# A fused lookup, two-layer CIN and MLP kernel: z products moved from VectorE to GpSimd, sum banks moved back to VectorE

## What was changed

- The z products of steps 2 to 7 are issued by GpSimd, ahead of its sums of parts 0, 1 and 2. Step 1's stay on VectorE.
- Parts 1 and 3 give four banks to each engine instead of five and three; such a part has no merge on GpSimd, and its fold writes to `parts`.
- The three units of a step's fp32 product stand together, behind bank 0 of part 3 (in the first step behind bank 5 of part 2).
- Last step: of four far products GpSimd makes two, from a copy of y0's last columns that VectorE makes; VectorE makes the other two. GpSimd's sums of acc0 and acc1 stand behind its work of a part.

```diff
-TAKES = ("ADAADADA",) * DC
+TAKES = ("ADAADADA", "ADADADAD") * (DC // 2)
-Z_AT = ((0, 1), (0, 6), (1, 4))
-MM_AT = ((0, 7), (1, 5), (2, 0))
+Z_AT = (0, 1, 2)
+MM_AT = (3, 0)
-FIRST_MM_AT = ((2, 2), (2, 5), (2, 7))
-Y0_AT = (3, 1)
+FIRST_MM_AT = (2, 5)
+Y0_AT = (3, 2)
-RELU_AT = (1, 3)
+RELU_AT = (1, 0)
-FAR_AT = ((0, 1), (0, 6), (1, 1), (1, 6))
-FAR = F // len(FAR_AT)
+FAR_BY_POOL = (0, 1)
+FAR_AT = ((0, 4), (1, 6))
+FAR = F // (len(FAR_BY_POOL) + len(FAR_AT))
...
+            def product(v, u):
+                p, js, part = v % 2, slices(u), rows_of(u)
+                if u == 0:
+                    pool.wait_ge(x_loaded[p], X_LOADS * NDMA * ((v + p) // 2))
+                pool.wait_ge(unit_done, NU * (v - 2) + u + 1)
+                nc.gpsimd.tensor_tensor(z[part, js, :], xs[p][part, js, :],
+                                        xp[p][part, :, :].broadcast_to((part.stop, len(UNITS[u]), COLS)),
+                                        ALU.mult).then_inc(z_made, 1)
+
+            def far_product(i):
+                hs = slice(FAR * i, FAR * i + FAR)
+                if i == 0:
+                    pool.wait_ge(far_x_loaded, NDMA)
+                    pool.wait_ge(y0_last_made, 1)
+                nc.gpsimd.tensor_tensor(far_z[:, hs, :], far_z[:, hs, :], y0_last[:, :].unsqueeze(1).broadcast_to((P, FAR, P)),
+                                        ALU.mult).then_inc(far_z_by_pool, 1)
...
             def fold(q, e):
                 g, n = DC * q + e, FOLD_UNITS
                 pool.wait_ge(paired, g + 1)
-                if g:
-                    pool.wait_ge(merged, g)
-                nc.gpsimd.tensor_tensor(folded_sum[:, :, :], paired_sum[:, 0:n, :], paired_sum[:, n:, :],
-                                        ALU.add).then_inc(folded, 1)
+                if is_five(q, e):
+                    if g:
+                        pool.wait_ge(merged, g)
+                    to, made = folded_sum[:, :, :], folded
+                else:
+                    if g >= DC:
+                        pool.wait_ge(reduced, g - DC + 1)
+                    to, made = parts[:, e, FOLD_AT:PART_UNITS, :], merged
+                nc.gpsimd.tensor_tensor(to, paired_sum[:, 0:n, :], paired_sum[:, n:, :], ALU.add).then_inc(made, 1)
...
             for q in range(QS):
                 for e in range(DC):
-                    if (q, e) == (QS - 2, DC - 1):
+                    if DC * q + e == D - 1:
+                        break
+                    if 0 < q < QS - 1 and e in Z_AT:
+                        product(q + 1, Z_AT.index(e))
+                    if q == QS - 1 and e in FAR_BY_POOL:
+                        far_product(FAR_BY_POOL.index(e))
+                    pair(q, e)
+                    fold(q, e)
+                    if is_five(q, e):
+                        merge(q, e)
+                    if (q, e) == (QS - 1, 0):
                         pool.wait_ge(acc0_made, QS)
                         sum_over(acc0[:, :], sum0, 1, sum0_made)
                     if (q, e) == (QS - 1, 1):
                         pool.wait_ge(acc1_made, QS - 1)
                         sum_over(acc1[:, :, :].rearrange("p e n -> p (e n)"), sum1, 2, sum1_made)
-                    if DC * q + e == D - 1:
-                        break
-                    pair(q, e)
-                    fold(q, e)
-                    merge(q, e)
...
+            def last_y0():
+                nc.vector.tensor_scalar(y0_last[:, :], ps_0[:, (DC - 1) * P:], 0.0, None, ALU.max).then_inc(y0_last_made, 1)
...
                         if q < QS - 1:
                             mm_at = FIRST_MM_AT if q == 0 else MM_AT
-                            if (e, k) in mm_at:
-                                unit(q + 1, mm_at.index((e, k)))
+                            if (e, k) == mm_at:
+                                for u in range(NU):
+                                    unit(q + 1, u)
```

More of the change, by code:

```diff
@@ L89, in banks_before, with folds_before @@
     return sum(len(banks_of(engine, *divmod(g, DC))) for g in range(DC * q + e))
+def folds_before(g):
+    return sum(len(banks_of("A", *divmod(i, DC))) > POOLED for i in range(g))
 POOLED = 4
@@ L193, in build @@
         w1_plain = sb("w1_plain", [P, F, N])
+        y0_last = sb("y0_last", [P, P])
         zb = xs[0][:, :, :].rearrange("b j c -> b (j c)").rearrange("b (e j p) -> b e j p", e=DC, j=U0)
@@ L280, in build @@
         far_z_made = sem("far_z_made")
+        far_z_by_pool = sem("far_z_by_pool")
+        y0_last_made = sem("y0_last_made")
         sum1_turned = sem("sum1_turned")
@@ L417, in low_filter_1, with is_five @@
                                             ALU.subtract).then_inc(w1_ready[k], 1)
+            def product(v, u):
[13 more added lines that the diff above has]
+                                        ALU.mult).then_inc(far_z_by_pool, 1)
+            def is_five(q, e):
+                return len(banks_of("A", q, e)) > POOLED
             def pair(q, e):
@@ L422, in pair @@
                 if g:
-                    pool.wait_ge(folded, g)
+                    if is_five(*divmod(g - 1, DC)):
+                        pool.wait_ge(folded, folds_before(g))
+                    else:
+                        pool.wait_ge(merged, g)
                 pool.wait_ge(act_taken, banks_before("A", q, e) + POOLED)
@@ L431, in fold @@
                 pool.wait_ge(paired, g + 1)
-                if g:
-                    pool.wait_ge(merged, g)
-                nc.gpsimd.tensor_tensor(folded_sum[:, :, :], paired_sum[:, 0:n, :], paired_sum[:, n:, :],
-                                        ALU.add).then_inc(folded, 1)
+                if is_five(q, e):
+                    if g:
+                        pool.wait_ge(merged, g)
+                    to, made = folded_sum[:, :, :], folded
+                else:
+                    if g >= DC:
+                        pool.wait_ge(reduced, g - DC + 1)
+                    to, made = parts[:, e, FOLD_AT:PART_UNITS, :], merged
+                nc.gpsimd.tensor_tensor(to, paired_sum[:, 0:n, :], paired_sum[:, n:, :], ALU.add).then_inc(made, 1)
             def merge(q, e):
                 g = DC * q + e
-                pool.wait_ge(folded, g + 1)
+                pool.wait_ge(folded, folds_before(g) + 1)
                 pool.wait_ge(act_taken, banks_before("A", q, e) + POOLED + 1)
@@ L690, in product @@
                     dve.wait_ge(x_loaded[p], X_LOADS * NDMA * ((v + p) // 2))
-                if v > 1:
-                    dve.wait_ge(unit_done, NU * (v - 2) + u + 1)
-                elif u == 0:
                     dve.wait_ge(first_done, 1)
@@ L699, in far_product @@
             def far_product(i):
-                hs = slice(FAR * i, FAR * i + FAR)
+                hs = slice(FAR * (len(FAR_BY_POOL) + i), FAR * (len(FAR_BY_POOL) + i + 1))
                 y0 = ps_0[:, (DC - 1) * P:].unsqueeze(1).broadcast_to((P, FAR, P))
@@ L829, in _ @@
                         if not last:
-                            z_at = FIRST_Z_AT if q == 0 else Z_AT
-                            if (e, k) in z_at:
-                                product(q + 1, z_at.index((e, k)))
+                            if q == 0 and (e, k) in FIRST_Z_AT:
+                                product(1, FIRST_Z_AT.index((e, k)))
                             if (e, k) == Y0_AT:
@@ L835, in _ @@
                                 low_y0(q + 1, slice(0, COLS), yl_made)
+                                if q == QS - 2:
+                                    last_y0()
                                 add_0(q + 1)
@@ L1027, in _ @@
                             mm_at = FIRST_MM_AT if q == 0 else MM_AT
-                            if (e, k) in mm_at:
-                                unit(q + 1, mm_at.index((e, k)))
+                            if (e, k) == mm_at:
+                                for u in range(NU):
+                                    unit(q + 1, u)
             pe.wait_ge(w1_plain_loaded, NDMA)
             pe.wait_ge(acc0_made, QS)
+            pe.wait_ge(far_z_by_pool, len(FAR_BY_POOL))
             pe.wait_ge(far_z_made, len(FAR_AT))
```

## The computation

```python
e = stack([tbl_f[ids[:, f]] for f in range(32)], axis=1)      # batch x 32 fields x 32 (d)
# CIN: two layers, the filters are W0 (32*32 -> 128) and W1 (32*128 -> 128)
z  = einsum('bhd,bmd->bhmd', e, e);   y0 = relu(einsum('bpd,pn->bnd', z, W0))
z  = einsum('bhd,bmd->bhmd', e, y0);  y1 = relu(einsum('bpd,pn->bnd', z, W1))
h = concat([sum_d y0, sum_d y1, dense_ctx], axis=1)           # batch x 272
h = relu(h @ W_top1 + b_top1); h = relu(h @ W_top2 + b_top2); out = h @ W_top3
```

## The kernel as it stood

| what | value |
|---|---|
| time, median of 3 | 271.69 us (271.64 to 271.82) |
| the profiled execution's own time | 269.13 us |
| its span, slowest core (cores 260.4 to 267.0) | 267.0 us |
| PE, DVE, ACT, POOL busy | 94%, 87%, 69%, 73% |
| 90 to 240 us (five and a half steps): PE, DVE, ACT, POOL busy | 147.0, 145.5, 121.2, 120.4 us |
| granted TensorE clock from 40 us on | 1.00 |
| start of one bank pass to start of the next, undisturbed | 0.227 us |
| the last VectorE reduction ends, the span ends | 259.8, 267.0 us |

### Profiler output for the unedited kernel

The page is one execution under the profiler, slowest core; times in us unless marked ns, Lnnn a source line. Parts: engine busy times, 40 slices in busy tenths (PEclk is TensorE's granted clock), DMA queues, the critical chain, the costliest instruction groups (busy, mean ns, idle before and its releaser), DMA issues.

```text
span 267.0 us, 3720 instructions; the slowest of 8 cores (260.4 to 267.0 us)
## 1 busy us (share of the span) xinstructions
PE 250.3 (94%) x1068; PEld 186.9 (70%) x1068; DVE 231.6 (87%) x415; ACT 184.7 (69%) x656; POOL 195.3 (73%) x126
## 2 busy tenths in 40 slices
PE   6747999999999999999999999999999999999985
PEld 2747476866875886588667866686768676888984
DVE  6415575996999899989998999899989998999992
ACT  3503075975975897779767976798679966999602
POOL 5763372798598489948994898489957996798950
PEclk9986999999999999999999999999999999999999
DMA  6994019883000970088008000600000000000000
GB/s 117 300 317 147 1 59 270 252 224 130 0 1 7 246 281 1 0 235 295 2 1 216 0 4 0 198 19 2 0 0 0 1 1 2 1 0 0 2 0 0
DMA packets 8469, 22.28 MB, mean 83 GB/s; under 512 B 1457, under 2 KB 1714, under 8 KB 8066
## 3 DMA queue, kind: packets, MB, share of 16 engines
q1 hardware_dynamic: 8032, 21.84, 27.9%
q0 software_dynamic: 416, 0.21, 0.4%
q10 hardware_dynamic: 2, 0.00, 0.0%
HBM read 21.25 MB, written 0.80 MB: 83 GB/s over the span
## 4 chain that ended last, share of the span: by engine, by line
DVE 43%; PE 33%; issue 19%; DMA 3%; ACT 0%; SPq 0%; DVEq 0%
DVE parts L625 15%; DVE y L637 11%; PE ps_a L949 9%; PE ps_d L949 8%; DVE z L695 8%; DVE parts L615 5%; PE ps L898 4%; PE ps_a L984 4%; DMA looked<-in_small_tables 3%; PE ps L955 2%; PE ps_d L984 2%; DVE acc L718 2%; PE ps L916 1%; DVE xs L659 1%; PE ps_d L1063 1%
## 5 line engine op out<-in xcount | busy, mean ns | idle before, releaser
L495 ACT ACTIVATE pools<-ps_a,rows 128x128 f32<-128x128 f32 x620 | 166.3, 434 | 39.7 <-PE ps_a L949 39.4
L425 POOL TENSOR_TENSOR paired_sum<-pools 128x1024 f32<-128x1024 f32 x31 | 74.8, 2412 | 39.5 <-ACT pools L495 39.5
L625 DVE SCALAR_TENSOR_TENSOR parts<-ps_d,rows,parts 128x128 f32<-128x128 f32 x248 | 68.2, 341 | 7.6 <-PE ps_d L949 7.3
L637 DVE TENSOR_REDUCE y<-parts 128x128 f32<-128x1024 f32 x31 | 62.1, 2004 | 0.0
L949 PE MATMUL ps_a<-wh,yh 128*128 128x512 f32 x155 | 60.4, 390 | 0.0
L949 PE MATMUL ps_a<-wl,yh 128*128 128x512 f32 x155 | 59.4, 407 | 0.4 <-ACT yh L535 0.4
L949 PE MATMUL ps_a<-wh,yl 128*128 128x512 f32 x155 | 56.4, 394 | 0.0
L434 POOL TENSOR_TENSOR folded_sum<-paired_sum 128x512 f32<-128x512 f32 x31 | 48.0, 1547 | 2.4
L444 POOL TENSOR_TENSOR parts<-folded_sum,pools 128x512 f32<-128x512 f32 x31 | 45.8, 1479 | 2.4
L695 DVE TENSOR_TENSOR z<-xs,xp 128x1024 f32<-128x1024 f32 (+1 forms) x21 | 44.5, 2119 | 0.0
L949 PE MATMUL ps_d<-wl,yh 128*128 128x512 f32 x93 | 39.2, 421 | 0.0
(11 more groups left out here) (103 smaller groups left out, 184.8 us busy)
## 6 DMA issues: line engine op xcount, KB each, us to landing
xs<-x_dram SPq DMA_DIRECT2D x28, 256.0 KB, 4.5
w_plain<-in_filter SPq DMA_DIRECT2D x1, 2048.0 KB, 11.6
looked<-x_last SPq DMA_DIRECT2D x1, 2048.0 KB, 12.4
looked<-in_small_tables SPq DMA_DIRECT2D x2, 960.0 KB
xp<-x_dram SPq DMA_DIRECT2D x7, 256.0 KB, 3.4
parts<-in_filter SPq DMA_DIRECT2D x1, 1024.0 KB
parts<-in_filter SPq DMA_DIRECT2D x2, 512.0 KB
w<-in_w_top SPq DMA_DIRECT2D x2, 512.0 KB, 6.0
```

What stands on the lines that cost most here:

```text
L425: nc.gpsimd.tensor_tensor(paired_sum[:, :, :], pools[:, e % 2, 0:n, :], pools[:, e % 2, n:2 * n, :], ALU.add).then_inc(paired, 1)
L495: ins = nc.scalar.activation(pools[:, e % 2, HB * a + i, :], ps_a[number % A_RING][:, i * N:(i + 1) * N], ACT.Copy, scale=rows[:, x:x + 1])
L625: ins = nc.vector.scalar_tensor_tensor(out=parts[:, e, i, :], in0=bank[:, i * N:(i + 1) * N], scalar=rows[:, x:x + 1], in1=parts[:, e, i, ...
L637: nc.vector.tensor_reduce(y1[:, e, :], parts[:, e, 0:PART_UNITS, :].rearrange("p u n -> p n u"), AX.X, ALU.add).then_inc(reduced, 1)
```

## A guess before measuring

The prediction took TensorE and VectorE as both nearly full in a 27.45 us step. From 271.7 us it took 3.0 for six steps and 0.7 for the last: 268.0 us, between 265.0 and 271.0.

## Measured

New time over old: 1.0225, so slower.

The changed kernel takes 277.91 us (277.49 to 278.32) against 271.66 us: ratio 1.0225, 95% interval 1.0211 to 1.0239. It is slower by 6.25 us. Ratios, here and in the table of experiments, leave out executions in which the cores of one die ran over 1% longer at a lower granted clock, so they can differ a little from the quotient of the medians.

The account below looks back on a forecast made before the run.

Parts of the forecast that it names:

- VectorE's load and GpSimd's load: Middle steps: VectorE's work falls from some 27.3 to 23.2 us; GpSimd, at 24 us, stays below TensorE's pace.
- The queue behind y0: Part 3 to part 1: y0 about 3.3 us behind the group, first bank emptied some 0.8 us too late for TensorE.
- What TensorE alone would need: Middle steps: 21.8 us of bank passes + 4.5 = 26.3 us, 1.1 less a step.
- The 0.5 us a step that the prediction took: Middle steps: gain expected from a range of 0.3 to 0.5, up to 1.1 us; 3 us over six steps.
- The last step: Last step: VectorE sheds about 2.5 us of far products, gains 1.1 of banks and a later merge; 0.7 us net less.
- The way to the other side: Middle steps: GpSimd late with z or merge, TensorE and VectorE wait; 0.7 us a step more, 275 us; slower 0.10.

## Afterwards

### Why the prediction was wrong

It forecast 268.0 us; the change made the kernel 6.25 us slower, 277.91 against 271.66 us.

**The main cause.** The change put VectorE's sum into acc1 (y1 added over the steps) in front of the first bank of part 1, inside a loop of dependences. From y0's low half VectorE works through the banks left of part 3, a reduction, part 0, another reduction and this sum, before it empties bank 1 of part 1 (13.4 us). TensorE needs that buffer for bank 7, and from there through the fp32 group to the next y0 it takes 14.9 us. The 28.3 us of the loop are the step, where it was 27.5. With the sum alone put back behind bank 3 of part 1, the kernel took 270.38 us, 7.5 less, with steps of 26.80 us.

**VectorE's load and GpSimd's load: right.** The prediction had VectorE freed of three products and GpSimd below TensorE's pace. GpSimd's z product measured 2.40 us, as its pair sum did, and in the changed kernel TensorE never waited for it in a middle step.

**The queue behind y0: right as a mechanism, mis-sized in one term.** The prediction had y0 3.3 us behind the fp32 group (measured: 182.17 against a group ending at 178.89) and VectorE emptying bank 1 of part 1 some 0.8 us after TensorE wants its buffer. Those 0.8 us hold only if the acc1 sum takes the 0.68 us that it took before. It takes 1.62 us, because it reads both operands from SBUF and is issued while GpSimd's fold runs, until 194.41. With the second operand read from PSUM the same instruction took 0.69 us beside a running fold, and the kernel 273.19 us, 4.7 less than the changed one.

The Trainium skill has the rule, in the page "SBUF — State Buffer", section "Who interferes with whom": "A DVE instruction with two SBUF inputs contends with a GpSimd instruction that reads SBUF", and one with at most one SBUF input, outside the 2-port modes, does not. By the same section issue order decides who blocks, so the sum, issued second, waits for the fold. The trace agrees with both halves: the sum ended 0.56 us after the fold (194.97 and 194.41), which is about its length alone, and with one operand in PSUM it lost nothing.

The kernel before already showed it. GpSimd's and VectorE's timelines of the kernel before, core 7:

```profile
185.39 2.38 POOL L425 TENSOR_TENSOR paired_sum<-pools 128x1024 f32<-128x1024 f32 x1
186.30 2.56 DVE L695 TENSOR_TENSOR z<-xs,xp 128x1024 f32<-128x1024 f32 x1
187.85 2.16 POOL L434 TENSOR_TENSOR folded_sum<-paired_sum 128x512 f32<-128x512 f32 x1
```

A z product on VectorE, issued while GpSimd's pair sum ran, ended 1.09 us after that sum did (187.77), and GpSimd's next fold took 2.16 us and not 1.29. The prediction priced neither.

**What TensorE alone would need: too low.** The prediction took 1.1 us a step from putting the three fp32 units together, down to 26.3 us. It read that from the room around the three places, the third of which also held a wait of 0.54 us for VectorE's z. Without waits the term is nearly nothing: in the changed kernel with its units apart again, TensorE's way from bank 7 of part 1 to the next y0 took 14.94 us against 14.87, and the step 28.33 against 28.28. With the units together and nothing else changed, the kernel before had steps of 27.42 us against 27.48. In the kernel with the sum put back, where TensorE's matmuls are busy for 135.0 of 135 us, the step was 26.80 us. That is 0.68 us less than the 27.48 of before, and about the size of that wait. From that, a lateness of 0.8 us leaves nothing: the kernel whose sum read PSUM had steps of 27.50 us, against 27.48 before. The 0.5 us a step that the prediction took was too hopeful even without the contention.

**The last step: the wrong sign.** Forecast was 0.7 us less; from the last y0 to the end it takes 37.8 us against 36.5, although y0 stands one bank later in its step. VectorE sheds two far products of 1.2 us, but takes one bank more in part 1 and one more behind y0 in part 3 (1.05 us each; the prediction counted 1.1 us for banks in all), 0.28 us for y0's copy, and 0.97 us more for the acc1 sum. The sum over these is 0.95 us more; the rest of the 1.3 us was not taken apart.

**The way to the other side.** It named GpSimd coming late with z or the merge, at 275 us. It happened in no middle step of the changed kernel. GpSimd made VectorE late in another way, by being busy when the acc1 sum was issued, for 1.1 us more.

**What stays open.** Core 7's first y0 came 2.6 us later and core 0's did not; that was not followed up. Nor was the last step's part undone by itself. With the sum put back the six steps gain 4 us on the kernel before and the kernel only 1.1. The profiles of core 7 show where the rest goes: its first y0 comes 1.6 us later, the last step takes 1.3 us more up to the top layers, and these take 1.6 us more. There TensorE was granted 0.50 (1.2 GHz), and their matmuls took 1.78 and 3.03 us from start to start where they take 1.00 and 2.23 at 1.00. Such a stretch may also be why the kernel before took 269.13 us in the profiled execution and 271.66 as its median. Its executions below 269.2 us had a mean clock of 0.987 on the slowest core, those above 271 us had 0.975 to 0.981. They were not traced, so this is not shown. If it holds, the change itself costs more than the 6.25 us, nearer to the 8.8 us between the two profiled executions.

### What to carry to other kernels

When two engines both wait for each other once an iteration, look for the loop: add up one engine's queue from the hand-over to the buffer it frees, and the other's from there to the next hand-over. An instruction that is cheap in busy time costs its full length inside that loop, and here next to nothing two of VectorE's banks further on. Joining pieces of work saves only what the changes between them cost, and that can be measured by taking them apart again: here 0.07 us a step. Moving work to GpSimd has a second price besides GpSimd's time: every VectorE instruction left that reads two operands from SBUF must be priced with the rest of a GpSimd instruction in front of it, and put where it has slack, or fed one operand from PSUM.

### What the runs showed of the hardware

VectorE's 128x512 fp32 sum of two SBUF operands took 0.68 us with GpSimd idle, 1.62 us when issued 0.2 us into a GpSimd fold of 1.29 us, and 0.69 us beside such a fold with one operand in PSUM. What it loses goes by what is left of GpSimd's instruction and not by its own size: the 128x128 sum of the last step takes 0.29 us, and 2.03 us in the kernel before where it is issued 0.47 us into GpSimd's pair sum of 2.36 us. This is VectorE's timeline of the kernel before, core 7:

```profile
252.75 2.03 DVE L653 SCALAR_TENSOR_TENSOR sum<-y,sum 128x128 f32<-128x128 f32 x1
...
257.71 0.29 DVE L653 SCALAR_TENSOR_TENSOR sum<-y,sum 128x128 f32<-128x128 f32 x1
```

It goes the other way too: GpSimd's merge, issued while the late acc1 sum still ran, took 1.60 us in place of 1.29, and a z product 2.86 us in place of 2.40 with the sum behind bank 3. In each of these cases it is the instruction issued second that lost time.

TensorE's granted clock fell to 0.50 in the top layers of some cores and not of others, in the same execution; from 40 us up to there it had been 1.00. There eight matmuls of 128x128 took 1.99 us and sixteen 2.80 us, in place of 1.16 and 2.00.
